# The q of a windowed attention projected with its dimensions on partitions, its lengths applied to the scores

**Trace summary.** One profiled execution on the slowest core, in us unless ns is written; L12 is line 12 of the kernel. 1 busy time (PEld: TensorE's weight loads), 2 busy tenths in 40 slices (PEclk: granted clock), 3 DMA queues, 4 the chain that ended last, 5 costly groups with the idle time before them and its releaser, 6 DMA issues. The chain is left out here.

```text
span 1831.6 us, 67475 instructions
## 1 busy us (share of the span) xinstructions
PE 1689.8 (92%) x30124; PEld 1045.9 (57%) x30124; DVE 1377.3 (75%) x1486; ACT 1041.1 (57%) x1357; POOL 1134.5 (62%) x578
## 2 busy tenths in 40 slices
PE   6774899999999998999999999999999999999986
PEld 4551465656555665666656565565656665666552
DVE  2972897787777877778868778778787887887832
ACT  2223565567556556556657656566756765665643
POOL 4763987565656666567656667656675665665611
PEclk9996899999999999999999999999999999999988
DMA  5000122122222112221213222213221221221210
GB/s 149 1 1 0 38 71 54 37 54 85 66 54 54 48 44 89 65 52 50 55 49 88 65 56 54 54 37 90 66 65 37 55 54 48 65 70 40 54 37 23
DMA packets 75892, 99.55 MB, mean 54 GB/s; under 512 B 22486, under 2 KB 35540, under 8 KB 75476
## 3 DMA queue, kind: packets, MB, share of 16 engines
q1 hardware_dynamic: 74916, 94.91, 19.0%
q10 hardware_dynamic: 688, 0.33, 0.1%
HBM read 18.64 MB, written 1.05 MB: 11 GB/s over the span
## 5 line engine op out<-in xcount | busy, mean ns | idle before, releaser
L674 POOL TENSOR_TENSOR rot<-rot 128x1024 f32<-128x1024 f32 x192 | 453.1, 2371 | 279.9 <-DVE rot L829 279.8
L680 POOL TENSOR_TENSOR rot<-rot,rsqrt 128x1024 f32<-128x1024 f32 x192 | 363.8, 1916 | 262.1 <-ACT rsqrt L725 262.1
L941 PE MATMUL ring<-w_qkv,xsA 128*128 128x512 f32 x768 | 373.2, 610 | 4.5 <-PEq L154 4.5
L716 ACT ACTIVATE squares<-ring 128x1024 f32<-128x1024 f32 x192 | 197.1, 1027 | 195.9 <-PE ring L941 195.5
L826 DVE TENSOR_TENSOR rot<-ring,rope_layer 128x1024 f32<-128x1024 f32 x192 | 234.7, 1222 | 90.2 <-ACT squares L716 77.6
L829 DVE TENSOR_TENSOR rot<-ring,rope_layer 128x1024 f32<-128x1024 f32 x192 | 233.0, 1214 | 0.0
L844 DVE TENSOR_REDUCE nmax_l<-ring 128x16 f32<-128x1024 f32 x96 | 117.2, 1220 | 154.0 <-PE ring L970 154.0
L837 DVE TENSOR_REDUCE ss<-squares 128x16 f32<-128x1024 f32 x192 | 220.4, 1189 | 0.2 <-issue 0.2
L955 PE MATMUL ring<-ident,rot 128*128 128x128 f32 x1536 | 208.6, 280 | 12.7 <-POOL rot L680 7.2
L988 PEld LDWEIGHTS ring<-pT,v_win 64*64 64x64 f32 x9216 | 194.2, 138 | 45.1 <-issue 45.1
L988 PE MATMUL ring<-pT,v_win 64*64 64x32 f32 x9216 | 206.2, 223 | 13.2 <-issue 13.2
(11 more groups left out here) (122 smaller groups left out, 2429.5 us busy)
## 6 DMA issues: line engine op xcount, KB each, us to landing
v_win<-v_tok SPq DMA_DIRECT2D x384, 128.0 KB, 2.4
v_win<-v_tok SPq DMA_DIRECT2D x384, 64.0 KB, 2.1
w_qkv<-in_L_ffn_Wqkv SPq DMA_DIRECT2D x18, 512.0 KB, 6.5
w_o<-in_L_ffn_Wo SPq DMA_DIRECT2D x24, 128.0 KB, 3.4
w<-in_L_ffn_W SPq DMA_DIRECT2D x6, 341.0 KB
xin<-in_L_attn_x SPq DMA_DIRECT2D x4, 256.0 KB, 4.6
rope<-in_rope SPq DMA_DIRECT2D x1, 1024.0 KB, 7.1
out<-e_rows SPq DMA_DIRECT2D x4, 256.0 KB, 2.3
```

The costliest lines, as they stand in the source:

```text
L674: nc.gpsimd.tensor_tensor(rot[:, x, n % 2, :], rot[:, x, n % 2, :], rot2[:, x, :], ALU.add).then_inc(rot_ready[x], 1)
L680: nc.gpsimd.tensor_tensor(hv, hv, yv[:, x * HEADS:(x + 1) * HEADS, None].broadcast_to([P, HEADS, DH]), ALU.mult).then_inc(unit_ready[x], 1)
L716: nc.scalar.activation(sqr[:, x, :], unit("qk"[x], n), ACT.Square).then_inc(sq_ready[x], 1)
L941: m = nc.tensor.matmul(ps[:, h * GT:(h + 1) * GT], c.xsA[:, tile_col(n):tile_col(n) + P], wt.qkv[:, layer % 2, f:f + GT], start=True, stop ...
```

**Timings so far.**

- time, median of 3: 1833.34 us (1832.29 to 1833.89)
- the profiled execution: 1833.4 us, span 1831.6 us
- PE busy, matmuls: 1689.8 us (92%), 30124
- PEld busy, weight loads: 1045.9 us (57%), 30124
- DVE busy: 1377.3 us (75%)
- ACT busy: 1041.1 us (57%)
- POOL busy: 1134.5 us (62%)
- DMA packets: 75892, 99.55 MB

**Task.**

```python
def attn_layer(x, Wqkv, qs, ksc, Wo):        # 16 heads of 64, window 32
    q, k, v = jnp.split(x @ Wqkv, 3, -1)     # then reshaped to b, h, n, d
    q = l2norm(q) * qs                       # l2norm(t) = t / max(norm(t), 1e-12)
    k = l2norm(k) * ksc
    q = q * cos * scale + rotate_half(q) * sin * scale
    k = k * cos / scale + rotate_half(k) * sin / scale
    out = local_attention(q, k, v)           # softmax(8 q k^T + mask) v, this window and the one before
    return out @ Wo
def ffn_layer(x, g, bln, W1, b1, W2, b2):
    a, gate = jnp.split(layernorm(x, g, bln) @ W1 + b1, 2, -1)
    return a * gelu(gate) @ W2 + b2
for i in range(6):
    x = attn_layer(shift_tokens(x), ...) + x
    x = ffn_layer(shift_tokens(x), ...) + x
```

**Patch.**

- The q columns of the projection weight are reordered on the host, and q is projected as eight matmuls of 128 columns with the weight as stationary. Partitions then hold dimensions, the columns tokens: 32 partitions hold one half of one head.
- VectorE rotates q with four products that also apply the q scale (a scalar of each partition), by a transposed table `ropeT`.
- Eight transfers a tile move the joined q from `rot` to the single `qT`; the q transposes and ScalarE's copy of them are gone.
- The two halves of q's squares are added by VectorE (`query_sums`), and four matmuls against `quarters` (128x4) sum them for each head, with tokens on partitions; this unit `qs` takes the place of `qT` in the ring.
- q is not multiplied by its inverse length. GpSimd multiplies the scores, after their maximum is subtracted, by it (`scale_scores`). Its q tables are gone.

```diff
+                nc.vector.tensor_reduce(c.quarters[:], c.ident[:].rearrange("p (h d) -> p h d", h=4), AX.X, ALU.add).then_inc(cast_ready, 1)
...
-LATE = {"q": 0, "k": 0, "v": 1, "qT": 1, "kT": 1, "S": 1, "PT": 3, "O": 3, "W": 7, "mean": 8, "var": 8, "h": 9, "y": 10}
-STEP = ("q", "PT", "k", "qT", "W", "O", "kT", "mean", "y", "v", "var", "S", "h")
+LATE = {"q": 0, "k": 0, "v": 1, "qs": 1, "kT": 1, "S": 1, "PT": 3, "O": 3, "W": 7, "mean": 8, "var": 8, "h": 9, "y": 10}
+STEP = ("q", "PT", "k", "qs", "W", "O", "kT", "mean", "y", "v", "var", "S", "h")
...
+        sqh = sb("square_sums", [P, NC // 2, P])
...
+                def move_q(n):
+
+                    sp.wait_ge(rot_ready[0], n + 1)
+                    if n >= 1:
+                        sp.wait_ge(filled["S"], n)
+                    for b in range(2):
+                        for r in range(2):
+                            src = 64 * b + 32 * r
+                            for e in range(2):
+                                dst = 64 * r + 32 * e
+                                sp.dma_start(qT[dst:dst + 32, 4 * b:4 * b + 4, :],
+                                             rot[src:src + 32, 0, n % 2, e * GT:(e + 1) * GT].rearrange("p (c t) -> p c t", t=P)
+                                             ).then_inc(q_moved[n % 2], 16)
...
                 for n in range(TILES):
+                    move_q(n)
                     build_windows(n)
...
-                def scale(x, n):
+                def scale_keys(n):
                     pool.wait_ge(rsqrt_ready, n + 1)
-                    pool.wait_ge(rot_ready[x], n + 1)
-                    hv = rot[:, x, n % 2, :].rearrange("p (h d) -> p h d", h=HEADS)
-                    nc.gpsimd.tensor_tensor(hv, hv, yv[:, x * HEADS:(x + 1) * HEADS, None].broadcast_to([P, HEADS, DH]),
-                                            ALU.mult).then_inc(unit_ready[x], 1)
+                    pool.wait_ge(rot_ready[1], n + 1)
+                    hv = rot[:, 1, n % 2, :].rearrange("p (h d) -> p h d", h=HEADS)
+                    nc.gpsimd.tensor_tensor(hv, hv, yv[:, HEADS:, None].broadcast_to([P, HEADS, DH]), ALU.mult).then_inc(unit_ready, 1)
+
+                def scale_scores(n):
+
+                    pool.wait_ge(rsqrt_ready, n + 2)
+                    pool.wait_ge(*read("S", n))
+                    nc.gpsimd.tensor_tensor(prob[:, n % 2], prob[:, n % 2],
+                                            yv[:, 0:HEADS].rearrange("p (c r) -> p c r", r=2)[:, :, :, None].broadcast_to([P, NC, 2, 2 * WIN]),
+                                            ALU.mult).then_inc(scaled_ready, 1)
...
+                    each(scale_scores, tile_at(i - 1, "S"))
                     each(lambda n: join(0, n), tile_at(i, "q"))
                     each(lambda n: join(1, n), tile_at(i, "k"))
                     each(normalise, tile_at(i - 1, "S"))
-                    each(lambda n: scale(0, n), tile_at(i, "q"))
-                    each(lambda n: scale(1, n), tile_at(i, "k"))
+                    each(scale_keys, tile_at(i, "k"))
...
                 def square(x, n):
                     act.wait_ge(filled["qk"[x]], n + 1)
                     if n >= 1:
-                        act.wait_ge(ss_ready, 2 * (n - 1) + x + 1)
+                        act.wait_ge((sqh_ready, ss_ready)[x], n)
                     nc.scalar.activation(sqr[:, x, :], unit("qk"[x], n), ACT.Square).then_inc(sq_ready[x], 1)
 
                 def rsqrt(n):
+
                     act.wait_ge(clamp_ready, n + 1)
                     if n >= 1:
-                        act.wait_ge(unit_ready[0], n)
-                        act.wait_ge(unit_ready[1], n)
+                        act.wait_ge(unit_ready, n)
+                    if n >= 2:
+                        act.wait_ge(scaled_ready, n - 1)
                     nc.scalar.activation(yv[:], ss[:], ACT.Ln, scale=SS_SCALE).then_inc(ln_done, 1)
                     act.wait_ge(ln_done, n + 1)
                     nc.scalar.activation(yv[:], yv[:], ACT.Exp, scale=-0.5).then_inc(rsqrt_ready, 1)
-
-                def q_columns(n):
-                    if n >= 1:
-                        act.wait_ge(filled["S"], n)
-                    evacuate("qT", n, qT[:].rearrange("p c t -> p (c t)"))
...
                 def exponentials(n):
-                    act.wait_ge(*read("S", n))
+                    act.wait_ge(scaled_ready, n + 1)
                     nc.scalar.activation(prob[:, n % 2], prob[:, n % 2], ACT.Exp, scale=8.0 * SS_SCALE).then_inc(exp_ready, 1)
...
-                def rotate(x, n):
+                def rotate_columns(n):
+
+                    def cols(ap):
+                        return ap.rearrange("p (c t) -> p c t", t=P)
+
+                    def table(w):
+                        return c.ropeT[:, w, None, (n % QT) * P:(n % QT + 1) * P].broadcast_to([P, NC // 2, P])
+
+                    layer, ps = n // LT, unit("q", n)
+                    half = [slice(e * GT, (e + 1) * GT) for e in range(2)]
+                    dve.wait_ge(sq_ready[0], n + 1)
+                    if n == 0:
+                        dve.wait_ge(qs_negated, 1)
+                    if n >= 2:
+                        dve.wait_ge(*moved(n - 2))
+                    for e in range(2):
+                        m = nc.vector.scalar_tensor_tensor(cols(rot[:, 0, n % 2, half[e]]), cols(ps[:, half[e]]),
+                                                           c.qs[:, layer, e:e + 1], table(0), ALU.mult, ALU.mult)
+                    m.then_inc(t1_ready[0], 1)
+                    if n >= 1:
+                        dve.wait_ge(rot_ready[0], n)
+                    for e in range(2):
+                        by = c.qs[:, layer, 0:1] if e else c.nqs[:, layer:layer + 1]
+                        m = nc.vector.scalar_tensor_tensor(cols(rot2[:, 0, half[e]]), cols(ps[:, half[1 - e]]), by, table(1),
+                                                           ALU.mult, ALU.mult)
+                    m.then_inc(drained[slot("q", n)], 1)
+
+                def rotate_rows(n):
                     def heads(ap):
                         return ap.rearrange("p (h e d) -> p h e d", h=HEADS, e=2)
 
                     def table(k):
-                        return rope[:, (n // LT) % 2, x, k, n % QT, :].rearrange(
+                        return rope[:, (n // LT) % 2, k, n % QT, :].rearrange(
                             "p (o e d) -> p o e d", o=1, e=2).broadcast_to([P, HEADS, 2, DH // 2])
 
-                    kind = "qk"[x]
-                    dve.wait_ge(sq_ready[x], n + 1)
-                    if n % LT == 0 and x == 0:
-                        dve.wait_ge(rope_ready, 6 * (n // LT + 1))
+                    dve.wait_ge(sq_ready[1], n + 1)
+                    if n % LT == 0:
+                        dve.wait_ge(rope_ready, 3 * (n // LT + 1))
                     if n >= 2:
-                        dve.wait_ge(filled["qT" if x == 0 else "kT"], n - 1)
-                    nc.vector.tensor_tensor(heads(rot[:, x, n % 2, :]), heads(unit(kind, n)), table(0), ALU.mult).then_inc(t1_ready[x], 1)
+                        dve.wait_ge(filled["kT"], n - 1)
+                    nc.vector.tensor_tensor(heads(rot[:, 1, n % 2, :]), heads(unit("k", n)), table(0), ALU.mult).then_inc(t1_ready[1], 1)
                     if n >= 1:
-                        dve.wait_ge(rot_ready[x], n)
-                    nc.vector.tensor_tensor(heads(rot2[:, x, :]), heads(unit(kind, n))[:, :, ::-1, :], table(1),
-                                            ALU.mult).then_inc(drained[slot(kind, n)], 1)
+                        dve.wait_ge(rot_ready[1], n)
+                    nc.vector.tensor_tensor(heads(rot2[:, 1, :]), heads(unit("k", n))[:, :, ::-1, :], table(1),
+                                            ALU.mult).then_inc(drained[slot("k", n)], 1)
+
+                def query_sums(n):
+
+                    dve.wait_ge(sq_ready[0], n + 1)
+                    if n >= 1:
+                        dve.wait_ge(filled["qs"], n)
+                    nc.vector.tensor_tensor(sqh[:].rearrange("p c t -> p (c t)"), sqr[:, 0, 0:GT], sqr[:, 0, GT:],
+                                            ALU.add).then_inc(sqh_ready, 1)
+
+                def query_lengths(n):
+
+                    dve.wait_ge(filled["qs"], n + 1)
+                    dve.wait_ge(ln_done, n + 1)
+                    nc.vector.tensor_scalar(ss[:, 0:HEADS].rearrange("p (b c r) -> p c b r", b=2, r=2),
+                                            unit("qs", n)[:, 0:HEADS].rearrange("p (c b r) -> p c b r", b=2, r=2),
+                                            1e-24, None, ALU.max).then_inc(drained[slot("qs", n)], 1)
 
                 def lengths(n):
+
                     if n >= 1:
                         dve.wait_ge(ln_done, n)
-                    for x in range(2):
-                        dve.wait_ge(sq_ready[x], n + 1)
```

(105 more changed lines are left out.)

24 lines of the change are left out of this document (12 added, 12 removed).

**Predicted.** TensorE was taken as the bound; 0.04 + 0.15 + 0.1 = 0.29 us a tile gave 28 us, less 3, over 1833: 1858 us if all shows. With some waits absorbed, 1848 us was predicted, range 1802 to 1895.

**Effect.** Change in run time: +5.8%.

The changed kernel takes 1935.63 us (median of 4, 1931.95 to 1946.16) against 1832.82 us for the kernel before on the same chip: a ratio of 1.0575, 95% interval 1.0529 to 1.0620. It is slower by about 103 us. The profiled execution has a span of 1930.2 us at a mean granted clock of 0.958 (the share of its full speed that TensorE was given); the one before had 1831.6 us at 0.967.

A forecast was written before the change was run, and what follows sets the result against it.

The forecast's parts named there:

- slower as the likeliest outcome: Whole kernel: chance 0.56 of slower, against 0.32 for faster and 0.12 for the same.
- the eight transfers of q a tile have most of a step to land and cost nothing: Transfers moving q each tile: enough time to land within a step, so priced at nothing.
- the eight weight loads of the small products, which stream 4 columns each, spend what the eight q transposes gave: TensorE, products against `quarters`: loads cost 0.9 us a tile, spending the 0.86 us gained by removing transposes.
- sixteen short passes of the q projection cost 0.15 us a tile more than four long ones: TensorE, q projection: each 128-column pass needs its own load, about as long as the pass; 0.15 us a tile added.
- VectorE does 0.4 us more a tile and gives ring slots back later, for 0.1 us a tile: VectorE stays below TensorE, but k rotation ends some 1.5 us later and ring slots return later; 0.1 us a tile added.
- The sum of 28 us for the arithmetic, less 3 for the tables,: TensorE's 0.04 + 0.15 + 0.1 = 0.29 us a tile, less 3 us once for GpSimd building half the tables.
- The q passes were priced at 14 us: TensorE, q projection: the term of 0.15 us a tile for sixteen passes with their own loads, over 96 tiles.
- the waits were priced at 10 us: TensorE's new waits on VectorE's later k rotation and ring slots: the term of 0.1 us a tile, over 96 tiles.

**Why the prediction was wrong.**

The forecast was 1848 us with a range of 1802 to 1895 and slower as the likeliest outcome. The direction held; the time was 1935.6 us, above the range. Main cause: TensorE waited for q's transfers, because one queue issued them behind the window transfers of v. With q's transfers issued first, and into two buffers in turn, the same kernel took 1876.4 us, ratio 1.0264 instead of 1.0575: about 57 of the 103 us. With the order alone changed it took 1884.8 us, which is about 46 of them by the ratios. Most of the rest is the changed arithmetic, 28 to 44 us, as told below.

- **That the eight transfers of q a tile have most of a step to land and cost nothing.** This step failed. They were priced at nothing without a count of what their queue issues in a step. A queue issues its transfers one by one, at a median of 591 ns for each of q, and the program put eight for the windows of v, which only become possible at the end of a step, ahead of eight for q. The sixteen took 11.5 us in the median and the last landed about 2 us later, in steps that mostly last 14 to 22 us (median 17.5 us). The trace shows 31 waits of up to 4.0 us, 64.6 us in all. The Trainium skill, page "DMA: Bandwidth & Descriptors", section "Issuing engines are not separate DMA queues", says that the time to initiate a transfer is usually small relative to the transfer. Here one issue was 0.59 us against 2.0 us from the issue to the landing. But issues in one queue add up where transfers overlap: eight issues in a row took 5.0 to 7.2 us.
- **The clock was left out.** After a wait of 3.59 us the granted clock was 0.64 in the 4 us that followed, and a pair of matmuls of 1.02 us took 2.08 us. Over the whole span the mean granted clock was 0.958, and 0.968 with only the order of the queue changed; by that edit TensorE's idle time fell by 29 us and its busy time, for the same matmuls, by 16 us (1723.8 to 1707.5 us). So a wait of TensorE in this kernel, which keeps it busy, costs more than its own length.
- **That the eight weight loads of the small products, which stream 4 columns each, spend what the eight q transposes gave.** Right. Both groups last about a microsecond, 0.95 us against 1.04 us, although one streams 4 columns a pass and the other 128. So the columns do not set the pace; that the loads do is the reading that is left. I had estimated 0.11 us a load, 0.9 us for the eight, and it was 0.88 us from the start of the eight to the start of the next unit.
- **That sixteen short passes of the q projection cost 0.15 us a tile more than four long ones.** Too high. From the start of q to the next unit it took 1.88 us in the changed kernel and 1.82 us before, 0.06 us more.
- **That VectorE does 0.4 us more a tile and gives ring slots back later, for 0.1 us a tile.** Too low. VectorE's busy time rose by 97 us, 1.0 us a tile, and one clamp, the instruction that keeps the summed squares above 1e-24, accounts for 95 us of that (below). The price of 0.1 us a tile, 10 us, is set against the 30 us of new idle time of TensorE in the next point.
- **The sum of 28 us for the arithmetic, less 3 for the tables,** came out a little low, and its size is in part luck. With q's transfers left out and TensorE's waits kept, the kernel was slower than before by a ratio of 1.0197 (1.0154 to 1.0240), 28 to 44 us. The q passes were priced at 14 us and cost 6; the waits were priced at 10 us, and TensorE's trace puts 30 us into idle time: 12 us at the scores (31.8 to 43.9 us, 3.4 of them once, for the first q), 10 us before the variance of the feed-forward (1.5 to 11.3 us), the rest in small pieces. What each engine's chain contributes to those was not tested one by one.
- **Contention between transfers and computation**, which I had not priced, cost 2 to 11 us. The 49 MB of q's transfers, sent to a buffer that nobody reads, moved the time from 1872.8 to 1875.2 us with TensorE's second wait kept, less than the runs can tell apart, and from 1816.3 to 1827.5 us without it, which they can. It falls on the scores: a burst of 128 matmuls took 1.46 us with the DMA engines 5% busy and 1.69 us with 47%.

One measurement is easily misread. Without q's transfers and without TensorE's wait for them the kernel took 1816.3 us, less than the kernel before. That reads as "the transfers cost 119 us and the arithmetic saves 12". But with a wait on something long done put back in front of the scores it took 1872.8 us. Some 48 us (by the ratios) to 56 us (by the times) of the difference came from taking away a wait that the kernel before has as well.

**What to carry to other kernels.**

Before a transfer replaces work of an engine, write down the program of its queue for one step, with the time of one issue read from the trace times the number of transfers, and ask what stands ahead of the one that matters; a free buffer and a long step do not help a transfer that is issued last. Moving the urgent transfers to the front is a small edit of one loop and gave back 46 of 103 us here. When a run leaves work out, keep its waits (on something long done), or it also measures the waits' own cost.

**What the runs showed of the hardware.**

- **A wait that is never late costs time in front of a burst of short matmuls.** The scores are 128 passes in 1.46 us. A second wait right before them, on a value reached a step earlier, cost 43 to 48 us over 96 tiles (1827.5 and 1875.2 us); 14 matmuls earlier it cost 9 to 15 us (1842.9 us). With it, idle time inside the scores that no engine explains is 40.1 us, without it 12.5 us. The gaps stand at fixed distances in TensorE's program: in the kernel before, the matmuls counted up to the first four in the scores are 1579, 2213, 3729 and 4993, and the distances from the first, 634, 2150 and 3414, are 5, 17 and 27 times 126.4 to 126.8. The Trainium skill, page "Runtime: NRT & Kernel Launch", section "Instruction fetch mechanics", says that instructions are fetched in blocks of 16 KiB, 256 instructions, and that crossing a block is mostly hidden. The trace agrees with the size: 126.4 matmuls with as many weight loads are 253 instructions, and this row of the changed kernel has 4.05 MB in 247 packets, 16.4 KB each:

```profile
q8 instruction: 247, 4.05, 0.9%
```

  It agrees with "mostly" as well: a burst of 128 matmuls and 128 loads is as long as a block, so each holds about one crossing, and in the kernel before 21 of 96 show a gap, of 0.9 to 2.4 us. It matters where the crossing falls: counted on at 126.4 matmuls, 58 crossings lie before the 80th matmul of a burst and none shows, 38 lie behind it and 21 show. That fetches are late there is what the positions suggest; why a satisfied wait makes more of them show (23 against 9 in the pair above) was not found.

- **Transfers in flight stretch a burst of short matmuls.** The same 128 matmuls took 1.46 us with the DMA engines 5% busy and 1.69 us with 47%, at a granted clock of 1.00 in both; the busy time of the scores was 143.4 us in all without q's transfers, 157.8 us with them, and 156.6 us with a quarter of their bytes.

- **A VectorE instruction on SBUF can last as long as a product of GpSimd beside it.** The clamp of 128x16 elements has a median of 1.87 us and a shortest time of 0.18 us. Here, in the changed kernel, it ran beside GpSimd's product and ended with it:

```profile
1160.23 1.86 DVE L918 TENSOR_SCALAR ss<-ss 128x16 f32<-128x16 f32 x1
```

```profile
1160.16 1.91 POOL L720 TENSOR_TENSOR l_prob<-l_prob,rsum 128x1024 f32<-128x1024 f32 x1
```

  All but one of the changed kernel's 97 clamps ran beside a GpSimd instruction and ended within 0.06 us of its end. Before the change 91 of 96 ran beside one too and 79 ended with it, but they began later in it, for a mean of 0.68 us against 1.65 us now. A clamp of the same size that reads PSUM took 0.17 us. The rows of the clamp, before and after:

```profile
L840 DVE TENSOR_SCALAR ss<-ss 128x32 f32<-128x32 f32 x96 | 65.4, 681 | 3.3
```

```profile
L918 DVE TENSOR_SCALAR ss<-ss 128x16 f32<-128x16 f32 x97 | 160.2, 1652 | 3.3
```
